# Scores formed in two orientations in the third stage of a two-layer kernel

### What is the reference?

```python
def _L1_xattn_ref(memory, query, seq_mask, b):        # memory (8, 1024, 512), query (8, 512, 256)
    H, depth = 8, 32
    Q = _split_heads(query, H) * depth ** (-0.5)
    k_mem, v_mem = jnp.split(memory, 2, axis=2)
    K, V = _split_heads(k_mem, H), _split_heads(v_mem, H)
    logits = jnp.einsum('bhqd,bhkd->bhqk', Q, K) + b[0]
    mask = seq_mask.astype(jnp.float32)[:, None, None, :]
    logits = logits + -1e+30 * (1.0 - mask)
    weights = jax.nn.softmax(logits, axis=-1)
    out = jnp.einsum('bhqk,bhkd->bhqd', weights, V)
    return out.transpose(0, 2, 1, 3).reshape(B, S, UNITS)

x = x + _L0_xattn_ref(_layernorm(x), ctx, ...)
x = x + _L0_ffn_ref(_layernorm(x), ...)
x = x + _L1_xattn_ref(ctx, _layernorm(x), mask, L1_xattn_b)
x = x + _L1_ffn_ref(_layernorm(x), ...)
```

### What was edited?

Only the third stage changes. Scores are formed as before, now by a product of depth 96, but only their row maximum is kept (of the masked scores; the pass still writes its 1024 columns to a scratch tile). The negated maxima of a group are split in two parts, turned to rows by TensorE, and put as two more rows under the turned queries, beside rows of ones under the turned keys. A second product of depth 98 then forms scores minus maxima with keys on partitions, for 128 keys by 512 queries of one head, and the exponential adds the mask of each key as its bias and writes turned probabilities, which the weighted values read. The turns of the probabilities and their copies are gone. The sum of the probabilities, which came with the exponential, is now formed by GpSimd, which adds two key tiles at a time, and by products with ones on TensorE. Keys and queries are turned unsplit, split when copied out of PSUM by ScalarE and VectorE, and packed by DMAs inside SBUF. Maxima are made a group ahead of the second scores, and operands two groups ahead. The third stage is now written without loops in the program.

```diff
+    SPLIT = 3 * DH
+    DEEP = SPLIT + 2
+    N = batches * GROUPS
...
+    RING = 4
+    PAIRS = MT // 2
...
+    UNITS = [
+        [("S", 1, 0), ("S", 1, 1), ("S", 1, 2)],
+        [("K", 2, 0), ("S", 1, 3), ("S", 1, 4)],
+        [("Q", 2, 0), ("S", 1, 5), ("S", 1, 6)],
+        [("S", 1, 7), ("S", 1, 8), ("S", 1, 9)],
+        [("T", -1, 0), ("S", 1, 10), ("S", 1, 11)],
+        [("M", 1, 0), ("S", 1, 12), ("S", 1, 13)],
+        [("S", 1, 14), ("S", 1, 15)],
+        [("M", 1, 1)],
+    ]
+    FIRST = -2
+    TOTALS = {4: 0, 6: 1, 8: 2, 10: 3}
...
+        top = [sb(f"top{i}", [P, GH, QT]) for i in range(2)]
+        ml = [sb(f"ml{i}", [P, QT, P], F32R) for i in range(2)]
+        pT = [sb(f"pT{i}", [P, GH, S]) for i in range(RING)]
+        ps = [sb(f"ps{i}", [P, GH, S]) for i in range(2)]
+        pvs, sms, o = sb("pvs", [P, S]), sb("sms", [P, S]), sb("o", [P, QT, GD])
...
+        st = [es.enter_context(nc.psum_tensor(f"c_st{i}", [P, S], F32)) for i in range(2)]
+        pv = es.enter_context(nc.psum_tensor("c_pv", [P, S], F32))
+        sm = es.enter_context(nc.psum_tensor("c_sm", [P, S], F32))
...
+            def pack_keys(X):
+                i, n = place["K", X, 0]
+                sp.wait_ge(kh_done, X + 1)
+                for e in range(GH):
+                    own = slice(e * DH, (e + 1) * DH)
+                    for part in range(2):
+                        sp.dma_start(kT[X % 3][part * DH:(part + 1) * DH, e, :].bitcast(F32), kh[own, :].bitcast(F32)
+                                     ).then_inc(k_packed[X % 3], 16)
+                sp.wait_ge(slot_free[i], n + 1)
+                for e in range(GH):
+                    sp.dma_start(kT[X % 3][2 * DH:3 * DH, e, :].bitcast(F32),
+                                 kl[e * DH:(e + 1) * DH, :].bitcast(F32)).then_inc(k_packed[X % 3], 16)
...
+            def add_pair(G, j):
+                c = tile(G, 2 * j + 1)
+                pool.wait_ge(st_free[1], exps(G, 2 * j + 1))
+                wait(pool, sums_done, G * PAIRS + j - 1)
+                nc.gpsimd.tensor_tensor(ps[j % 2][:, :, :], pT[(c - 1) % RING][:, :, :], pT[c % RING][:, :, :], ALU.add
+                                        ).then_inc(ps_done, 1)
...
+                e, t = s // QT, s % QT
+                for n in range(2):
+                    mm = nc.tensor.matmul(out[:, n * 512:(n + 1) * 512], qT[X % 3][0:SPLIT, e, t * P:(t + 1) * P],
+                                          kT[X % 3][0:SPLIT, e, n * 512:(n + 1) * 512], start=True, stop=True)
+                mm.then_inc(full, 1)
...
+            def turn_maxima(X, i):
+                pe.wait_ge(m_ready, X * 2 + i + 1)
+                out, full = acquire(("M", X, i))
+                for t in range(QT):
+                    mm = nc.tensor.transpose(out[:, t * P:(t + 1) * P].bitcast(F32R), ml[i][:, t, :], identr[:, :])
+                mm.then_inc(full, 1)
...
-            def transposes(gr, s):
-                pe.wait_ge(exp_done, gr.step(s) + 1)
-                for k in range(2):
-                    wait(pe, tb_free[k], gr.step(s))
-                    for j in range(4):
-                        m = (4 * k + j) * P
-                        mm = nc.tensor.transpose(tb[k][:, j * P:(j + 1) * P], p[s % 2][:, m:m + P], ident[:, :])
-                    mm.then_inc(tb_full[k], 1)
...
+            def logits(G, kt, e):
+                i, n = logit_slot(G, kt, e)
+                if kt == 0 and e % 2 == 0:
+                    pe.wait_ge(m_rows, G * 2 + e // 2 + 1)
+                elif kt == 0:
+                    j, turned = place["M", G, e // 2]
+                    pe.wait_ge(slot_free[j], turned + 1)
+                wait(pe, st_free[i], n)
+                nc.tensor.matmul(st[i][:, :], kT[G % 3][0:DEEP, e, kt * P:(kt + 1) * P], qT[G % 3][0:DEEP, e, :],
+                                 start=True, stop=True).then_inc(st_full[i], 1)
...
+            def weighted_values(G, kt):
+                pe.wait_ge(st_free[1], exps(G, kt))
...
+                    mm = nc.tensor.matmul(pv[e * DH:(e + 1) * DH, :], v[G % 2][:, kt, e * DH:(e + 1) * DH],
+                                          pT[tile(G, kt) % RING][:, e, :], start=(kt == 0), stop=(kt == MT - 1))
+                mm.then_inc(pv_step, 1)
...
+            def totals(G, j):
+                pe.wait_ge(ps_done, G * PAIRS + j + 1)
+                if j == 0:
+                    wait(pe, copied, G * 2)
+                for e in range(GH):
+                    mm = nc.tensor.matmul(sm[e * DH:(e + 1) * DH, :], ones[:, :], ps[j % 2][:, e, :],
+                                          start=(j == 0), stop=(j == PAIRS - 1))
+                mm.then_inc(sums_done, 1)
...
+            for G in range(FIRST, N + 1):
+                for kt in range(MT):
+                    todo = units(G, kt)
+                    if 0 <= G < N:
+                        logits(G, kt, 0)
+                        logits(G, kt, 1)
+                    if todo:
+                        shared(todo[0])
+                    if 0 <= G < N:
+                        logits(G, kt, 2)
+                        logits(G, kt, 3)
+                    if kt and 0 <= G < N:
+                        weighted_values(G, kt - 1)
+                    if not kt and 0 <= G - 1:
+                        weighted_values(G - 1, MT - 1)
+                    if totals_at(G, kt):
+                        totals(*totals_at(G, kt))
+                    for unit in todo[1:]:
+                        shared(unit)
...
+            def maxima_rows(X, i):
+                src = filled(("M", X, i))
+                nc.scalar.copy(qT[X % 3][SPLIT:DEEP, 2 * i, :], src[0:2, 0:S]).then_inc(m_rows, 1)
+                act.wait_ge(m_rows, X * 2 + i + 1)
+                j, _ = place["M", X, i]
+                nc.scalar.copy(qT[X % 3][SPLIT:DEEP, 2 * i + 1, :], src[64:66, 0:S]).then_inc(slot_free[j], 1)
...
+                i, n = logit_slot(G, kt, e)
+                c = tile(G, kt)
+                if e == 0:
+                    if kt == 0:
+                        act.wait_ge(penalty_done, (G // 2) * 2 + 2)
+                    wait(act, pv_step, c - RING + 1)
+                    if c >= RING:
+                        act.wait_ge(ps_done, (c - RING) // 2 + 1)
+                act.wait_ge(st_full[i], n + 1)
+                nc.scalar.activation(pT[c % RING][:, e, :], st[i][:, :], ACT.Exp,
+                                     bias=pen_key[(G // 2) % 2][:, kt:kt + 1], scale=1.0).then_inc(st_free[i], 1)
...
+                nc.vector.tensor_tensor_reduce(plain[s % 2][:, :], src[:, :], penalty[:, :], 1.0, -BIG, ALU.add, ALU.max,
+                                               top[X % 2][:, e, t:t + 1]).then_inc(free, 1)
...
-            def store_turned(gr, s):
-                dve.wait_ge(tb_full[1], gr.step(s) + 1)
-                t = (s // GH) % 2
-                nc.vector.tensor_copy(pt[s // US][:, s % GH, 4:8, t * P:(t + 1) * P],
-                                      tb[1][:, :].rearrange("p (k q) -> p k q", k=4)).then_inc(tb_free[1], 1)
...
+                src = top[X % 2][:, 2 * n:2 * n + 2, :]
+                high, low = (ml[n][:, :, w:P:64].rearrange("p t e -> p e t") for w in range(2))
+                nc.vector.tensor_scalar(high, src, -1.0, None, ALU.mult).then_inc(m_high, 1)
+                dve.wait_ge(m_high, X * 2 + n + 1)
+                nc.vector.scalar_tensor_tensor(out=low, in0=src, scalar=-1.0, in1=high.bitcast(F32), op0=ALU.mult,
+                                               op1=ALU.subtract).then_inc(m_ready, 1)
...
+                src, free = filled(("T", X, 0))
+                nc.vector.reciprocal(rden[:, :, :], src[:, S:2 * S].rearrange("p (t e d) -> p t e d", t=QT, e=GH)[:, :, :, 0]
+                                     ).then_inc(rden_done, 1)
```

More of the change, by code:

```diff
@@ L1315, in cross_attention_8 @@
     GD = GH * DH
[L1316 to L1329, removed]
@@ L1330, in cross_attention_8 @@
-    BIG = 3e38
[L1332 to L1370, removed]
@@ L1372, in open_slot @@
-    def open_slot(name):
-        n = OPEN.index(name)
-        return n % 2, n // 2
[L1376 to L1392, removed]
+    SPLIT = 3 * DH
@@ new lines, in cross_attention_8, with units, tile @@
+    DEEP = SPLIT + 2
+    N = batches * GROUPS
+    BIG = 3e38
+    RING = 4
+    PAIRS = MT // 2
+    UNITS = [
[8 rows of a table added]
+    ]
+    FIRST = -2
+    TOTALS = {4: 0, 6: 1, 8: 2, 10: 3}
+    def units(G, kt):
+        return [(kind, G + ahead, n) for kind, ahead, n in UNITS[kt] if 0 <= G + ahead < N]
+    place = {}
+    for G in range(FIRST, N + 1):
+        for kt in range(MT):
+            for unit in units(G, kt):
+                place[unit] = (len(place) % 2, len(place) // 2)
+    def tile(G, kt):
+        return G * MT + kt
@@ L1394, in wait, with logit_slot, exps, totals_at @@
+    def logit_slot(G, kt, e):
+        n = tile(G, kt) * GH + e
+        return n % 2, n // 2
+    def exps(G, kt):
+        return logit_slot(G, kt, GH - 1)[1] + 1
```

(234 more changed lines are left out.)

271 lines of the change are left out of this document (100 added, 171 removed).

### What did one profiled run look like?

The page is one execution under the profiler, slowest core; times in us unless marked ns, Lnnn a source line. Parts: engine busy times, 40 slices in busy tenths (PEclk is TensorE's granted clock), DMA queues, the critical chain, the costliest instruction groups (busy, mean ns, idle before and its releaser), DMA issues. The chain is left out here.

```text
span 4025.9 us, 69761 instructions
## 1 busy us (share of the span) xinstructions
PE 3578.4 (89%) x24306; PEld 2733.1 (68%) x24306; DVE 2690.7 (67%) x5148; ACT 1979.8 (49%) x3242; POOL 1130.4 (28%) x976
## 2 busy tenths in 40 slices
PE   7999999999999999999999999997454999999788
PEld 6777777777777777777777777775233666666577
DVE  5765767566566666657666666664786888888644
ACT  3444445344444434434444444443344888878422
POOL 3322322323233232323323323321012232232122
PEclk8999999999999999999999999999697999999899
DMA  2000001001000100100110010000112111111111
GB/s 77 23 29 29 18 29 35 14 23 39 29 15 29 35 23 14 43 25 14 38 34 15 14 43 24 14 24 22 62 47 84 33 53 42 57 52 37 44 42 32
DMA packets 173395, 136.79 MB, mean 34 GB/s; under 512 B 7136, under 2 KB 163168, under 8 KB 173152
## 3 DMA queue, kind: packets, MB, share of 16 engines
q1 hardware_dynamic: 173152, 133.62, 10.7%
HBM read 116.82 MB, written 16.78 MB: 33 GB/s over the span
## 5 line engine op out<-in xcount | busy, mean ns | idle before, releaser
L719 DVE CUSTOM_DVE_ANT_0 a_scored<-a_slot,a_zero 128x1024 f32<-128x1024 f32 x512 | 626.6, 1224 | 668.1 <-PE a_slot L489 652.3
L640 ACT ACTIVATE a_probs<-a_scored,a_bias 128x1024 f32<-128x1024 f32 x512 | 591.1, 1154 | 487.6 <-DVE a_bias L723 487.0
L500 PE MATMUL a_tb<-a_ident,a_probs 128*128 128x128 f32 x4096 | 559.9, 279 | 88.9 <-DVE a_pt L729 76.8
L500 PEld LDWEIGHTS a_tb<-a_ident,a_probs 128*128 128x128 f32 x4096 | 488.9, 144 | 182.0 <-DVE a_pt L729 88.1
L516 PE MATMUL a_pv<-a_pt,a_v 128*64 128x256 f32 x4096 | 531.1, 397 | 2.7 <-issue 2.7
L343 POOL TENSOR_SCALAR a_kst<-a_k_raw 128x1024 fp32r<-128x1024 f32 x128 | 132.2, 1051 | 1240.8 <-ACT a_k_raw L622 1240.8
L646 ACT COPY a_pt<-a_tb 128x512 f32<-128x512 f32 x512 | 298.8, 584 | 221.4 <-PE a_tb L500 219.7
L516 PEld LDWEIGHTS a_pv<-a_pt,a_v 128*64 128x64 f32 x4096 | 274.4, 139 | 162.5 <-issue 66.6
L729 DVE COPY a_pt<-a_tb 128x512 f32<-128x512 f32 x512 | 348.8, 681 | 40.3 <-PE a_tb L500 40.3
L1751 DVE CUSTOM_DVE_ANT_0 c_masked<-c_slot,c_penalty 128x1024 f32<-128x1024 f32 x256 | 312.6, 1221 | 32.1 <-PE c_slot L1590 28.0
L1669 ACT ACTIVATE c_probs<-c_masked,c_shift 128x1024 f32<-128x1024 f32 x256 | 295.1, 1153 | 46.0 <-DVE c_shift L1751 45.2
(11 more groups left out here) (222 smaller groups left out, 7261.5 us busy)
## 6 DMA issues: line engine op xcount, KB each, us to landing
a_ctx_in<-in_ctx SPq DMA_DIRECT2D x32, 512.0 KB, 4.8
a_wk_raw<-in_L_xattn_Wkv SPq DMA_DIRECT2D x64, 256.0 KB, 2.7
a_wv_raw<-in_L_xattn_Wkv SPq DMA_DIRECT2D x32, 512.0 KB, 3.7
a_wq_raw<-in_L_xattn_Wq SPq DMA_DIRECT2D x64, 128.0 KB, 2.4
c_k_in<-in_ctx SPq DMA_DIRECT2D x16, 512.0 KB, 4.3
c_v<-in_ctx SPq DMA_DIRECT2D x16, 512.0 KB, 3.9
a_xn<-in_x SPq DMA_DIRECT2D x8, 512.0 KB, 4.3
a_xo<-in_x SPq DMA_DIRECT2D x8, 512.0 KB, 4.1
```

Of the source, the lines that this page charges most:

```text
L500: mm = nc.tensor.transpose(tb[k][:, j * P:(j + 1) * P], p[s % 2][:, m:m + P], ident[:, :])
L640: nc.scalar.activation(p[s % 2][:, :], scored[s % 2][:, :], ACT.Exp, bias=bias[:, s:s + 1], scale=SCALE, accum_out=dsum[:, s:s + 1]).then_ ...
L719: nc.vector.tensor_tensor_reduce(scored[s % 2][:, :], src[:, :], zero[:, 0:1].to_broadcast([P, M]), 1.0, LEAST, ALU.add, ALU.max, rowmax[: ...
```

### How fast was the old version?

| | before |
|---|---|
| median of 3 runs | 4024.56 us (4023.27 to 4026.35) |
| profiled execution, span | 4025.9 us |
| TensorE, VectorE, ScalarE, GpSimd busy, whole span | 89%, 67%, 49%, 28% |
| TensorE busy from 3400 to 3600 us, inside the third stage | 184.85 of 200.00 us |
| VectorE, ScalarE, GpSimd busy there | 161.94, 162.36, 56.48 us |
| TensorE clock granted there | 0.99 of full speed |

### Faster or slower?

The edit cost 1.0% of the run time.

The kernel became slower: 4065.08 us (4062.81 to 4069.29, 4 runs) against 4025.45 us beside it, a ratio of 1.0101 (95% interval 1.0087 to 1.0116), some 40 us.

A forecast was written before the change was run, and what follows sets the result against it. The prediction took TensorE to bound the third stage. 16 x 0.3 + 28 - 12 gave about 20 us, taken as 14 us because the old groups held waits too: 4038 us, range 3985 to 4085.

The forecast's parts named there:

- 5 us for 16 slightly longer groups: Third stage, groups of heads: 16 x 0.3 us, from 40.7 us a group before to 41 us.
- TensorE sets the pace, so count TensorE: Third stage: TensorE needs 2.06 us of a 2.54 us score step; VectorE and ScalarE wait for it.
- 3% of waiting: Third-stage groups: allowance on top of 39.8 us of TensorE work a group, giving 41 us.
- One key tile (an eighth of a group) takes 5.0 us of work, of which eight products of 512 columns take 2.9 us: Third stage, TensorE: products 2.9 us, weighted values 1.14 us, sums by ones 0.57 us, turns 0.37 us a tile.
- the 0.42 us for a product with new weights: Third-stage score products: two took 0.64 us in a step; behind others, each with its own weights, 0.42 us.
- the rival that I named: Third-stage score products: new weights hidden, eight cost 0.32 us each, tile 4.6 us, kernel near 3990 us; no separate chance.
- A group takes 41 us: Third stage, one of 16 groups of heads: 39.8 us of TensorE work plus waiting, against 40.7 us before.
- 28 us ahead of the loop, 12 us back: Third-stage ends: maxima before the first exponential cost about 28 us; one group's scores leaving the loop return about 12 us.

### Why the forecast had the sign right and the size a third

The forecast was 4038 us, 14 us slower, within 3985 to 4085 us, and slower was given a chance of 0.50. The kernel measured 4065.08 us against 4025.45 us, 40 us slower.

The main cause of the 40 us: the change adds 45 us at the two ends of the third stage (6.4 us more before the first scores, where operands are now packed, 30.8 us of maxima before the first exponentials, 8.0 us more at the end, for the sums). Its 16 groups of heads, which with less work on TensorE could have paid for that, took 662 us where they had taken 661, since TensorE waited at two hand-offs, and the order of work there cost 52 us. With only those two orders changed (a small GpSimd operation one place earlier, one unit of score products earlier in TensorE's order) the stage fell from 742.0 to 690.2 us, under the 695.6 us of before, and the ratio of the times from 1.0101 to 0.9977 (0.9958 to 0.9996).

The forecast's sum was 28 us of maxima ahead of the loop, 5 us for 16 slightly longer groups, less 12 us for a last group without scores beside it: some 20 us, of which 14 were taken. In the trace the maxima were 30.8 us, and the groups, the shorter last one included, 1.3 us longer where the sum has them 7 us shorter. The largest gap is a term that the sum put at nothing: the packing at the start and the sums at the end, 14.4 us. In the profiled execution the stage grew by 46.5 us, and the other stages were 8 us shorter.

- "TensorE sets the pace, so count TensorE": half right. Its busy time in 660 us of groups fell from 610 to 560 us, so work alone didn't set the groups after the change. The other step that failed was to add only 3% of waiting to the sum of work. From 3200 to 3700 us TensorE waited 76.8 us, 15%.
- "One key tile (an eighth of a group) takes 5.0 us of work, of which eight products of 512 columns take 2.9 us": too much, and 2.9 us doesn't follow from its own prices, since six products at 0.42 us and two at 0.32 us make 3.16 us. In an ordinary tile of the changed kernel the eight took 2.3 us. I took the 0.42 us for a product with new weights from a mean duration of 424 ns in the fourth stage. A mean is the length of one matmul, not the distance between two, and that mean mixed both clock levels. The fourth stage's own timeline has the distances, 0.23 us where the granted clock was 1.00, and 0.43 us where it read 0.71 over 4 us, at half for a part of them:

```profile
3859.90 0.39 PE L1940 MATMUL d_ph<-d_xTl,d_w1h 128*128 128x512 f32 x1
3860.13 0.40 PE L1940 MATMUL d_ph<-d_xTh,d_w1l 128*128 128x512 f32 x1
...
3868.13 0.63 PE L1940 MATMUL d_ph<-d_xTh,d_w1h 128*128 128x512 f32 x1
3868.56 0.63 PE L1940 MATMUL d_ph<-d_xTl,d_w1h 128*128 128x512 f32 x1
```

  In the changed kernel, four score products in a row took 1.02 us, 0.26 us each. The Trainium skill says in "TensorE: Matmul & The Clock Gate" (Step-by-step: what each phase is for) that the next weights load while the current matmul runs; these distances agree with it, since a load of weights took 0.19 us in the fourth stage and is not added to them. So the rival that I named, weights hidden and a tile of 4.6 us or less, was true of the work; the time didn't follow it, because the waits ate the gain. With both hand-offs mended a group in the middle took 37.8 to 39.3 us, 4.7 to 4.9 us a tile with its waits.
- "A group takes 41 us": 42.4 to 43.2 us in the middle of the stage. That it came so near was luck: two errors nearly cancelled, 39.8 us of work where the trace has about 36, and 1.2 us of waiting where it has 6.6 (15% of a group).
- The longest waits were not looked for. VectorE stood 8.7 to 8.9 us in six of eight batches for one root of 1.03 us, which GpSimd had behind a 4.56 us addition, which waited for the group's last exponentials. TensorE then stood 1.8 us the first time and 2.7 to 3.1 us the other five. Behind one of these waits, of 2.74 us, the granted clock read 0.51 and 0.63 in windows of 4 us where it had been 1.00. The root one place earlier shortened the stage by 26.2 us. The same page of the Trainium skill (Architectural detail: the array is 16× 32×32, not 1× 128×128) says that VectorE and GpSimd keep strictly to their order and only TensorE pulls weight loads ahead; the trace agrees: VectorE's next maximum pass ran only after the normalisation had its root.
- The other wait: two units of score products (each the scores of one maximum pass) back to back and a third unit two products later, in two PSUM slots that VectorE frees after 1.22 us each; 0.5 to 0.7 us were lost in most tiles, though VectorE was busy only 398 of 660 us. One unit ahead of the weighted values shortened the stage by 26.4 us.
- "28 us ahead of the loop, 12 us back": the depth was 30.8 us, and the last group, without scores beside it, took 27.8 us, 15 us less than one of the middle. What I missed lies around it: 24 packing DMAs issued one after the other, with the first score 6.4 us later than before, and 8.0 us at the end for the last addition of GpSimd, the sums by ones and their turn.
- Leaving out the first group's maxima shortened the stage by 25.2 us in the changed kernel and by 16.8 us with the waits mended. Up to the end of the first group both traces win the same, 16.5 and 15.7 us; the rest of the 25.2 us lies in later groups and at the end, which that edit does not touch. The packing was not tried by itself, nor were the waits and the lower clock behind them told apart.

### What carries over to other kernels?

In this kernel, work taken off the engine that sets the pace paid only once its next waits were short: after a rewrite, read the order of each engine for a small operation behind a long one, and for two buffers that are filled back to back and emptied at a steady rate. Count the depth of a pipeline at both ends, where operands must be packed and sums closed, and not only its middle. Take the rate of matmuls from start times in a timeline at a known clock, never from a mean duration.

### What did the runs show of the hardware that I had not expected?

TensorE's clock fell to its lower level (0.51 granted over 4 us, 1.2 GHz) behind a wait of 2.74 us and was there for most of the next 8 us, in which TensorE was busy 7.2 us; behind the five other waits at that place, of 1.8 to 3.1 us, the lowest reading over 4 us was 0.50 to 0.73. The mean over 660 us of groups was 0.93 against 0.99 before. GpSimd's additions of two 2048-column tiles (4.57 us each, 64 of them) did not slow VectorE's maximum pass: its median was 1220 ns against 1224 ns before, and the longest of 256 took 1226 ns in both. What showed of the packing inside SBUF at the start of the stage was the issue: eight DMAs of 128 KB took 5.32 us on SyncE's queue, and all 24 took 15.5 us. The DMA engines were busy for 0.36 of the time in the groups, against 0.14 before.
